# The order of maxima and values products in a streamed softmax attention

## What was changed

In TensorE's program the second product for a step's maxima moves ahead of the values product. The even steps have no values product and stay as they are. Nothing is added or taken away; VectorE's and ScalarE's programs, the numbers of the products in the ring and the banks are the same.

```diff
                 for s in range(STEPS):
                     scores(u, g, s, nxt)
                     take_max(s, 0)
+                    take_max(s, 1)
                     if s % 2:
                         k = (s - 3) // 2
                         if k >= 0:
                             values(u, g, k, nxt)
                         elif not first:
                             values(u - 1, (g - 1) % NG, STEPS // 2 - 1, True)
-                    take_max(s, 1)
                     if s == SUMS_AT[0] and not first:
                         sums_turn(u - 1, 1, sums_at(0, 1) % 3 if nxt else sums_at(u - 1, 1) % 3)
```

## The program it belongs to

```python
q = split_heads(_mlp(x, q_w1, q_b1, q_w2, q_b2))
k = split_heads(_mlp(x, k_w1, k_b1, k_w2, k_b2))
v = split_heads(_mlp(x, v_w1, v_b1, v_w2, v_b2))
attn = jnp.einsum('bhqd,bhkd->bhqk', q, k) * scale
attn = jax.nn.softmax(attn, axis=-1)
out = jnp.einsum('bhqk,bhkd->bhqd', attn, v)
out = out.transpose(0, 2, 1, 3).reshape(Bx, Nx, C)
return out @ proj_w + proj_b
```

## The kernel as it stood

| | |
|---|---|
| median of 3 runs | 1816.54 us (1813.44 to 1817.74) |
| profiled execution: its time, its span | 1813.63 us, 1811.9 us |
| TensorE matmul, busy | 1441.7 us (80%) |
| VectorE busy | 1064.8 us (59%) |
| ScalarE busy | 946.7 us (52%) |
| stretch 800 to 900 us: TensorE, VectorE, ScalarE busy | 92.36, 90.55, 74.43 us |
| the same stretch, granted TensorE clock | 1.00 |
| share of the chain that ended last | TensorE 49%, VectorE 21%, issue 16% |

### One profiled run, no edit

The page is one execution under the profiler, slowest core; times in us unless marked ns, Lnnn a source line. Parts: engine busy times, 40 slices in busy tenths (PEclk is TensorE's granted clock), DMA queues, the critical chain, the costliest instruction groups (busy, mean ns, idle before and its releaser), DMA issues.

```text
span 1811.9 us, 24553 instructions
## 1 busy us (share of the span) xinstructions
PE 1441.7 (80%) x7305; PEld 621.1 (34%) x7306; DVE 1064.8 (59%) x2606; ACT 946.7 (52%) x1253; POOL 339.3 (19%) x463
## 2 busy tenths in 40 slices
PE   4657499999899979999999998999999871009992
PEld 2434355555456641222222222222222141005551
DVE  2442466566433328888888897888888166002224
ACT  1233276766554420777777776777777930004441
POOL 3001100010054420000000000000000051763442
PEclk9878599999999985999999999999999985559996
DMA  9400000000013241000000000000000010122215
GB/s 286 115 0 1 0 1 1 1 1 1 1 53 87 70 121 19 1 19 18 18 19 18 19 18 20 19 18 19 18 1 1 1 47 0 52 57 45 61 37 155
DMA packets 71680, 65.24 MB, mean 36 GB/s; under 512 B 8192, under 2 KB 62521, under 8 KB 71175
## 3 DMA queue, kind: packets, MB, share of 16 engines
q1 hardware_dynamic: 67207, 56.27, 11.5%
q0 software_dynamic: 4352, 7.50, 1.4%
HBM read 32.81 MB, written 32.19 MB: 36 GB/s over the span
## 4 chain that ended last, share of the span: by engine, by line
PE 49%; DVE 21%; issue 16%; POOL 6%; ACT 5%; DMA 1%; DVEq 1%; SPq 0%; POOLq 0%; ACTq 0%
DVE m L1668 15%; PE banks L1160 8%; PE banks L1001 6%; PE banks L1118 6%; PE banks L1069 4%; PE banks L1298 3%; POOL slot_rows L613 3%; PE banks L872 3%; PE banks L873 3%; PE banks L874 3%; PE banks L1306 2%; PE banks L1147 2%; ACT shared L767 2%; PE banks L866 2%; PE banks L1024 2%
## 5 line engine op out<-in xcount | busy, mean ns | idle before, releaser
L1668 DVE TENSOR_REDUCE m<-banks 128x1 f32<-128x512 f32 x1024 | 634.8, 682 | 86.8 <-PE banks L1118 86.1
L782 ACT ACTIVATE shared<-banks 128x1024 f32<-128x1024 f32 x512 | 498.9, 1022 | 150.0 <-PE banks L1147 150.0
L1118 PE MATMUL banks<-shared 48*128 48x512 bf16 x1024 | 346.8, 404 | 28.0 <-DMA shared<-k_parts 8.4
L1160 PE MATMUL banks<-shared,v_unit 128*9 128x512 f32 x2048 | 269.4, 598 | 24.7 <-ACT o_sb L772 24.2
L1147 PE MATMUL banks<-shared 51*128 51x512 bf16 x1024 | 259.8, 386 | 23.9 <-ACT shared L767 17.5
L1118 PEld LDWEIGHTS banks<-shared 48*128 48x128 bf16 x1024 | 84.4, 94 | 423.9 <-DVE m L1668 393.4
L854 ACT ACTIVATE shared<-banks,ffn_b 128x360 f32<-128x360 f32 x96 | 53.8, 560 | 204.3 <-PE banks L1298 204.3
L1001 PE MATMUL banks<-shared,moe_w 128*128 128x512 f32 x288 | 146.7, 592 | 0.0
L1552 DVE TENSOR_TENSOR shared<-shared,banks 128x512 f32<-128x512 f32 x128 | 88.0, 687 | 93.3 <-ACT shared L713 82.2
L704 ACT ACTIVATE shared<-banks 128x512 f32<-128x512 f32 x144 | 85.8, 596 | 88.8 <-PE banks L874 88.8
L866 PE MATMUL banks<-ident,shared 128*128 128x128 f32 x288 | 50.9, 316 | 73.2 <-DVE shared L1355 63.3
(11 more groups left out here) (248 smaller groups left out, 2034.0 us busy)
## 6 DMA issues: line engine op xcount, KB each, us to landing
q_parts<-shared SPq DMA_DIRECT2D x48, 128.0 KB, 2.3
k_parts<-shared SPq DMA_DIRECT2D x48, 128.0 KB, 2.3
shared<-q_parts SPq DMA_DIRECT2D x64, 96.0 KB, 2.5
shared<-k_parts SPq DMA_DIRECT2D x64, 96.0 KB, 2.6
slot_rows<-far_row SPq DMA_DIRECT2D x1, 4455.0 KB, 35.9
shared<-slot_rows SPq DMA_DIRECT2D x8, 556.9 KB, 5.3
token_rows<-zero_row SPq DMA_DIRECT2D x1, 4096.0 KB, 46.7
shared<-token_rows SPq DMA_DIRECT2D x16, 256.0 KB, 5.0
```

The source lines that it names most:

```text
L782: act.activation(PB[:, (s % 4) * 2 * BLK:(s % 4 + 1) * 2 * BLK], bank(pair_of_banks, 2), ACT.Exp, scale=SCALE1).then_inc(M["d_read"], 1)
L1118: pe.matmul(bank(MAXBANKS[which]), QS[rows, q0:q0 + P], KS[rows, k0:k0 + BLK], start=True, stop=True)\
L1160: last = pe.matmul(PS[32 * j:32 * j + VW, 6 * BLK:7 * BLK], v_unit[g % 2][:, (kt * G + j) * VW:(kt * G + j + 1) * VW], PB[:, (s % 4) * 2 * ...
L1668: dve.tensor_reduce(m_2[:, col:col + 1], bank(MAXBANKS[which]), AX_X, ALU.max).then_inc(M["d_maxread"], 1)
```

## Expected

VectorE's reductions were taken to bound the second attention, with TensorE waiting for banks. Ordinary pairs (31 us) and turns of the maxima (12 us) gave +43 us, less a few us in the first units: 1857 us, range 1828 to 1880.

## Timing with the edit

The edit cost 1.4% of the run time.

The changed kernel took 1841.49 us (1840.57 to 1841.93, 4 runs) against 1816.05 us (1813.44 to 1817.74, 4 runs): ratio 1.0141, 95% interval 1.0123 to 1.0158, so 25.4 us slower. Its profiled span is 1840.0 us.

The account below looks back on a forecast made before the run.

Parts of the forecast that it names:

- The pace by VectorE, and no slack: Second attention: reductions 0.62 us apart set the pace; three banks last 1.76 us against 1.71 before, 1.94 after; idle 0.17 us.
- The sum of ordinary steps: Ordinary pairs of steps in the second attention: some 180 lose 0.17 us each, 31 us slower.
- opposite case: Slack above 0.05 us: ordinary pairs stay at 2.48 us, gaps behind turns fill, time 1795 us; faster given chance 0.08.
- the turns of the sums: Steps near the turns of the sums in the second attention: change about nil.
- The turns: Behind 30 turns of the maxima, values product and turn stand together: estimated 0.4 us each, 12 us slower.
- The low clock: First units, clock partly low and TensorE slower in any order: a few us less loss.

## Afterwards

### Why the forecast held, and which of its terms were off

The main cause: in the attention VectorE reduces maxima from a ring of three PSUM banks, and the new order puts both the values product and the next step's two scores products between two fillings of that ring. In ordinary steps that stretch grew from 1.30 to 1.52 us, VectorE's stock of filled banks runs out within it, and four reductions take 2.69 us instead of 2.48 us. At a turn of the maxima the values product, the turn and the scores now stand in one such stretch, and VectorE's gap there grew from 0.84 to 1.19 us. With the first maxima product of the even step put ahead of the scores, and all else as in the changed kernel, the kernel took 1815.9 us beside 1813.8 us of the kernel before, so that 23 of the 25 us went (the 27 half units, of 16 steps each, that ran wholly at the full clock took 19.7 us more than before in the changed kernel and 1.2 us more in this one); with the scores put into that stretch in the old order, and no two maxima products of an odd step side by side, it took 1829.5 us, 15.7 us more than before. The neighbours themselves, and the wait for a bank ahead of the values product, are not the cause.

**The pace by VectorE, and no slack: right.** The prediction read the eleven reductions 0.62 us apart as the pace and derived that VectorE's stock lasts 1.76 us from the start of a maxima product, against 1.71 us until the next is ready before and 1.94 us after, a gap of 0.17 us. The gap is 0.20 us and the period grew by 0.21 us. Its own figures give 0.18 us, and one reading in them was off without harm: it counted a read as 0.62 us, its spacing, and put 0.10 us from its end to the next product; the read lasts 0.69 us and the chain after shows 0.05 us, which comes to nearly the same. The whole forecast hung on a slack of 0.05 us, read from starts and ends in a few lines of the timeline.

**The sum of ordinary steps: mis-sized.** It took 180 pairs of steps, six of the eight of each half unit (16 steps), times 0.17 us, which is 31 us. Each half unit has only three new gaps of 0.20 us, with the lost overlap (reductions in a row start 0.06 to 0.08 us ahead of the end of the one before, which a gap takes away) 0.69 us or 21 us for 30 half units. And the pair behind a turn of the maxima got better: its gap fell from 0.59 to 0.21 us, since the second product now stands ahead of the values product and VectorE, short of work there, has one more bank to read. That is 11 us back, which the prediction knew only as part of its opposite case and left out of its sum. Together some 10 us, not 31. Around the turns of the sums, where it expected nil, one gap fell by 0.21 us (at the step whose values product waits for ScalarE to copy the sums) and others grew by 0.32 us: 0.11 us lost, 3 us in all.

**The turns: right, a little high.** It said 0.4 us for each of 30 turns, 12 us. The gap grew from 0.84 to 1.19 us, 0.35 us. With the new order in the turns' steps alone the kernel took 9.8 us more, and with it everywhere but there 16.3 us more.

**The low clock: wrong in sign.** The prediction took a few us off for the first units, where TensorE runs partly at the low clock, as it would be slower there in any order. But there the new order costs more. The timeline of VectorE at the low clock, first in the kernel before, then in the changed kernel:

```profile
732.06 5.62 DVE L1668 TENSOR_REDUCE m<-banks 128x1 f32<-128x512 f32 x9 [1.27 <-PE banks L1118]
```

```profile
734.34 2.49 DVE L1668 TENSOR_REDUCE m<-banks 128x1 f32<-128x512 f32 x4 [1.69 <-PE banks L1118]
738.52 2.48 DVE L1668 TENSOR_REDUCE m<-banks 128x1 f32<-128x512 f32 x4 [1.70 <-PE banks L1118]
```

At a granted clock of 0.50 (the 1.2 GHz level) the gap behind a values product is 1.27 us in the old order and 1.69 us in the new one, 0.42 us more, and four reductions take 4.18 us. And the low clock lasted longer. TensorE in stretches of 3 us (length, busy, products, granted clock, share of DMA, GB/s), first before, then after:

```profile
729.00:732.00 3.00, 3.00 (x16) 0.50 0.02 5
732.00:735.00 3.00, 3.00 (x23) 0.92 0.00 0
```

```profile
732.00:735.00 3.00, 3.00 (x15) 0.50 0.02 5
...
741.00:744.00 3.00, 3.00 (x16) 0.57 0.00 0
```

The first two half units behind the pause at the start lost 4.35 us; at 0.77 us each 1.5 us would be their share, so some 3 us came on top. Another 1 us came the same way behind a pause of TensorE in the middle of the attention. The clock rose at about 732 us before and 743 us after. TensorE's busy time does not tell why: it reads 3.00 of 3 us ahead of the rise in both kernels, but it reads so too from 700 to 709 us, where a stretch of 3 us holds only 6 products. The late rise was seen in two profiles, one of each kernel with the new order as it stands in the ordinary steps (the changed kernel, and the one with the old order at the turns alone), and not in the other four, among them the one with the new order and the first product of the even steps ahead of the scores; why it came late was not tried and stays open.

**The strongest opposite case, a slack larger than 0.05 us:** not so. The relief behind the turns on which it rested is real, 0.38 us each, but the ordinary steps outweigh it.

In all: 21 us of new gaps in ordinary steps, 11 us less behind the turns, 10 us at the turns of the maxima, 3 us at those of the sums and about 4 us at the low clock, 27 us by the half unit of the first and the last batch; with the 0.70 us by which the half units in the middle batches grew, instead of 0.77, it is the 25.9 us of the trace, beside 25.4 us measured. The sum of 43 us was too high by its first term, 31 us for what came to 10, and the low clock, taken off where it added 4 us, hid part of that. The sign and the mechanism were read rightly; that 1841.5 us lies inside the range owes something to its width, which began at 1828 us.

Side by side there was nothing for the 64-row products to win. By the Trainium skill ("TensorE: Matmul & The Clock Gate", Part 3, "Packing small matmuls — row/col tiling"), products in different row groups of the array run at the same time. The trace agrees: two scores products took 0.39 us together, as long as one maxima product alone, and the product behind them started 0.23 us after them. But in the old order the second maxima product (rows 64 to 127) already stood beside the next scores product of rows 0 to 63, and both started at 909.94 us; the new order only moves the seam. By the Trainium skill ("TensorEngine Tiling (Array Packing)", Key Properties), a change of the tiling mode drains TensorE. The trace fits this: from the start of a maxima product to that of a values product it is 0.32 us, from a scores pair to a maxima product 0.23 us; the values product is also of another type (float32), and no run tells the two apart. Either order changes between 64-row and full-height products twice in a pair of steps, so this alone favours neither.

### What to carry to other kernels

Where an engine feeds another through a ring of buffers, lay out the time line between two fillings: the longest stretch of other work between them, plus the time to fill, has to be shorter than what the filled buffers last. Moving one instruction out of that stretch, or into it, can matter more than what it does for its neighbours; here 0.22 us more in a stretch with 0.05 us to spare opened a gap of 0.20 us in each ordinary pair of steps that had had none. And count a per-step loss against the gaps that each kind of step already has: some steps absorb it, and some get better by the same move.

### What was not expected of the hardware

VectorE's idle time ahead of the reductions grew by 15.7 us while their stretch grew by 25.9 us: 7.3 us of the rest stand ahead of the reciprocals, and back-to-back reductions overlap by 0.06 to 0.08 us, which each gap takes away. And the low clock of TensorE can return to the high one 11 us later with only the order of the products changed.
